# Order of TensorE's work at the end of a pair of heads, in an attention and feed-forward layer

**Profiler page.** How to read it: one execution, slowest core, us unless ns; L and a number is a source line. 1 busy time by engine, 2 the same in 40 slices (tenths; PEclk the granted TensorE clock), 3 DMA queues, 4 the chain that set the end, 5 groups by cost and what they waited for, 6 DMA issues and landing times.

```text
span 591.8 us, 21057 instructions
## 1 busy us (share of the span) xinstructions
PE 538.2 (91%) x8838; PEld 414.7 (70%) x8838; DVE 414.9 (70%) x1310; ACT 298.3 (50%) x860; POOL 277.2 (47%) x296
## 2 busy tenths in 40 slices
PE   5687999899999999999999999999999989999965
PEld 4465886677777777777776767687777767777744
DVE  6666758386867768586868585858686775858663
ACT  1427736455454637363645554645545372636442
POOL 6581007346463627272727373554646362725131
PEclk9599999999999999999999999999999999999979
DMA  8900019370615244352607080807061432500002
GB/s 300 359 4 1 2 34 425 142 296 28 246 80 207 118 153 172 112 214 69 255 26 299 3 323 3 320 6 298 26 248 78 179 146 95 230 12 2 2 2 73
DMA packets 19679, 82.65 MB, mean 140 GB/s; under 512 B 4736, under 2 KB 8960, under 8 KB 11008
## 3 DMA queue, kind: packets, MB, share of 16 engines
q1 hardware_dynamic: 19584, 81.29, 35.2%
HBM read 80.24 MB, written 1.05 MB: 137 GB/s over the span
## 4 chain that ended last, share of the span: by engine, by line
PE 62%; DVE 22%; issue 9%; ACT 5%; DMA 1%; SPq 0%; DVEq 0%; ACTq 0%
PE bank L594 11%; PE bank L577 10%; PE bank L462 8%; PE bank L444 8%; PE bank L547 6%; PE bank L569 5%; DVE s_neg L1000 3%; DVE c_g L1070 3%; PE bank L633 2%; PE bank L585 2%; PE bank L453 2%; DVE turned_o L1043 2%; ACT turned_o L790 2%; PE bank L615 1%; DVE c_p L1073 1%
## 5 line engine op out<-in xcount | busy, mean ns | idle before, releaser
L392 POOL TENSOR_TENSOR prob_pad<-prob_pad,rloc 128x384 f32<-128x384 f32 (+1 forms) x128 | 101.3, 800 | 250.5 <-DVE rloc L1034 247.0
L774 ACT ACTIVATE prob_pad<-s_neg,ncol 128x192 f32<-128x192 f32 (+1 forms) x256 | 111.7, 438 | 68.1 <-DVE ncol L1000 67.9
L790 ACT COPY turned_o<-bank 128x512 f32<-128x512 f32 (+1 forms) x128 | 64.8, 557 | 69.4 <-PE bank L569 69.3
L444 PE MATMUL bank<-xr_h,pw_h 128*128 128x512 f32 x192 | 79.1, 412 | 5.9 <-issue 4.3
L1039 DVE TENSOR_TENSOR acc<-acc,bank 128x512 f32<-128x512 f32 x64 | 44.0, 688 | 52.7 <-PE bank L594 52.7
L1000 DVE CUSTOM_DVE_ANT_0 s_neg<-bank,mask_l 128x192 f32<-128x192 f32 (+1 forms) x256 | 74.1, 344 | 6.3 <-PE bank L547 5.1
L462 PE MATMUL bank<-conv_w,kvb 128*32 128x64 f32 x4096 | 72.8, 221 | 4.5 <-issue 4.2
L444 PE MATMUL bank<-xr_l,pw_h 128*128 128x512 f32 x192 | 75.8, 395 | 0.0
L444 PE MATMUL bank<-xr_h,pw_l 128*128 128x512 f32 x192 | 75.6, 394 | 0.0
L462 PEld LDWEIGHTS bank<-conv_w,kvb 128*32 128x32 f32 x4096 | 61.0, 110 | 15.2 <-issue 13.0
L594 PE MATMUL bank<-out_w,turned_o 128*128 128x256 f32 x256 | 63.8, 392 | 2.1 <-DVE turned_o L1043 0.8
(11 more groups left out here) (159 smaller groups left out, 949.8 us busy)
## 6 DMA issues: line engine op xcount, KB each, us to landing
conv_w<-in_conv_dram SPq DMA_DIRECT2D x64, 1024.0 KB, 9.2
proj_w<-in_proj_dram SPq DMA_DIRECT2D x16, 384.0 KB, 3.6
raw<-in_w_dram SPq DMA_DIRECT2D x2, 1024.0 KB, 10.6
out_w<-in_L_attn_w_out_dram SPq DMA_DIRECT2D x16, 128.0 KB, 2.0
acc<-in_L_attn_inp_dram SPq DMA_DIRECT2D x4, 256.0 KB, 3.1
pos_T<-in_pos_dram SPq DMA_DIRECT2D x1, 1024.0 KB, 7.4
out_dram<-acc SPq DMA_DIRECT2D x4, 256.0 KB, 2.2
conv_b<-in_bias_dram SPq DMA_DIRECT2D x16, 16.0 KB, 12.0
```

The source lines that it names most:

```text
L392: pool.tensor_tensor(out=prob[:, b % 4, :, lo:KW], in0=prob[:, b % 4, :, lo:KW], in1=rloc[:, b].unsqueeze(2).broadcast_to([P, 2, KW - lo]) ...
L444: last = pe.matmul(ps[:], w[:, kt, j, :], x[:, kt, half * 512:half * 512 + 512], start=(n == 0), stop=(n == len(parts) - 1))
L774: act.activation(prob[:, b % 4, h, lo:KW], s_neg[:, b % 2, h, lo:KW], ACT.Exp, bias=ncol[:, b, h:h + 1], scale=-1.0, accum_out=lsum[:, b, ...
L790: act.copy(turned_o[:, 0, sub, lo:], p_pt[sub][:, lo:]).then_inc(pt_evac, 1)
```

**Timings so far.**

| what | value |
|---|---|
| time, median of 3 runs | 591.74 us (591.58 to 593.68) |
| the profiled execution's own time | 593.54 us |
| span of the profile | 591.8 us |
| PE (TensorE matmul) busy | 538.2 us, 91% |
| DVE (VectorE) busy | 414.9 us, 70% |
| ACT (ScalarE) busy | 298.3 us, 50% |
| POOL (GpSimd) busy | 277.2 us, 47% |
| mean granted clock of TensorE | 0.982 of full speed |

**Reference program.**

```python
q, k, v = jnp.split(x @ w_qkv, 3, axis=-1)               # 32 heads, 64 wide
kb = (k + k_pos).reshape(b, H, nc, 64, DH)                # vb likewise
ck = jnp.einsum('bhnti,hoit->bhno', kb, kc_w) + kc_b      # the convolution; cv likewise
comp = softmax(mask(q @ [mem_k, ck].T * SCALE)) @ [mem_v, cv]
local = softmax(mask(q @ [prev_k, k].T * SCALE)) @ [prev_v, v]   # blocks of 128 queries
out = (cw0 + cw1) * local + cw2 * comp
return out @ w_out
```

**Patch.** For all pairs but the last, the convolution's last group goes ahead of the transposes of step 3, and the first logits of the next pair go ahead of probabilities times V of step 3. No instruction is added or removed. The lists of the other engines are unchanged.

```diff
                 pv(2)
                 y(0)
                 y(1)
+                if prep:
+                    conv(nx, 48, CBS).then_inc(conv_done, 1)
                 turn_probs(3)
                 if prep:
-                    conv(nx, 48, CBS).then_inc(conv_done, 1)
+                    sims(p + 1, nx, 0)
                 pv(3)
-                if prep:
-                    sims(p + 1, nx, 0)
                 y(2)
                 y(3)
```

**Outcome.** Slower: a run takes 3.0% more time than it did.

| | before | after |
|---|---|---|
| time, median | 591.74 us | 610.08 us (608.50 to 610.72, 4 runs) |
| ratio, 95% interval | | 1.0295 (1.0258 to 1.0332) |
| profiled execution's own time | 593.54 us | 608.50 us |
| span of the profile | 591.8 us | 606.8 us |
| PE busy | 538.2 us, 91% | 539.2 us, 89% |

The kernel is slower by 18.3 us, beyond the upper end of the range. From the first TensorE work of the first pair (L604) to that of the last it is 473.9 us before and 488.8 us after, so 14.9 of the 15.0 us lie in the pair loop (worked out from the traces). TensorE's busy time is unchanged within 1 us, so the loss is waiting.

What follows compares the result with a forecast made beforehand. TensorE's list was taken to set the pair loop's pace, with a three-engine chain at each pair's end; 15 pairs times 1.03 us less a few hundredths gave about 15.1 us more, so 606.8 us, range 603.5 to 609.0.

Steps and rivals of the forecast that it cites:

- A chain through TensorE, ScalarE and VectorE bounds the pair's end: Pair's end: transposes 0.66 us, ScalarE's copies, probabilities times V 1.12 us, VectorE's copy 0.70 us, then the output product.
- the two fillers are nearly free in their old places: Pair's end: the convolution group lies over ScalarE's two copies, the next pair's logits (0.77 us) over VectorE's copy.
- The group ahead of the chain adds its full 1.03 us in each pair: Before step 3's transposes, which showed no wait for inputs: they start later by the full convolution group, 1.03 us.
- TensorE then idles 0.3 to 0.4 us before the product with V and about 0.75 us before the output product: Pair's end: logits alone fill ScalarE's 1.07 us of copies, nothing fills VectorE's copy; the same microsecond from the other side.
- Early logits start nothing early: VectorE's scores still stand behind its own copy; early logits only spare VectorE a short wait off the path.
- Nothing downstream absorbs the delay: Next pair's start follows the output product; the rival, slack at VectorE's compressed softmax, gave about 592 us, chance 0.03 (same).
- The sum of about 15.1 us: Pair loop: 15 pairs with a next pair, times 1.03 us less a few hundredths, so 606.8 us.
- a small wait that the group had left open: Pair's end before the change: a few hundredths of a microsecond, taken off the 1.03 us in each pair.

**Why the change costs 1.03 us in every pair, and what the prediction missed.**

The main cause: the convolution's last group, 1.03 us of TensorE work in each of 15 pairs, stood behind the transposes of step 3, where TensorE had to wait 1.1 us for ScalarE's copies in any case and the group took up all but 0.13 us of that wait. The change puts it ahead of the transposes, and the whole chain behind them (copies on ScalarE, probabilities times V, copy on VectorE, output product) starts later by its length. The stretch between the two output products grew from 3.70 to 4.73 us.

The table gives this stretch in one pair of each run's trace. "The logits" are those of the next pair, the other filler, which stood behind probabilities times V.

| what was run | stretch, us | times 15, beyond before | measured beyond before |
|---|---|---|---|
| before | 3.70 | | |
| the whole change | 4.73 | 15.5 | 18.3, 15.35 and 13.3 us in three measurements |
| the group alone moved | 4.73 | 15.5 | 15.85 us |
| the logits alone moved | 4.19 | 7.4 | 7.7 us |
| group cut to an eighth, order of before | 3.70 | 0 | -0.1 us, within the interval |
| group cut to an eighth, changed order | 3.95 | 3.8 | 3.45 us |

The prediction's points:

- A chain through TensorE, ScalarE and VectorE bounds the pair's end, and the two fillers are nearly free in their old places: shown for the group, by cutting it to an eighth in the order of before, which left the time at a ratio of 0.9989 (0.9970 to 1.0007). For the logits it rests on the trace alone; no run cut them.
- The group ahead of the chain adds its full 1.03 us in each pair: held. It was 1.03 us in the trace, and moving the group alone cost 15.85 us.
- TensorE then idles 0.3 to 0.4 us before the product with V and about 0.75 us before the output product: measured 0.46 and 0.79 us. Their sum is 1.25 us, of which 0.22 us was there before, so that 1.03 us is new.
- Early logits start nothing early, since VectorE's scores wait behind its own copy: held, up to a wait of 0.2 to 0.3 us that they spare VectorE; moved by themselves they cost 7.7 us, as they then hold back the product with V. With the group moved too they add nothing to be seen.
- Nothing downstream absorbs the delay: held. TensorE's waits for the compressed softmax were 11.2 us before and 11.3 us after.
- The sum of about 15.1 us, and with it 606.8 us and a top of 609.0 us: this is the step that failed. The measured difference was 18.3 us and the time 610.08 us. Two things in it were off. The full 1.03 us was lowered by a few hundredths for a small wait that the group had left open; the stretch grew by the whole 1.03 us (and the shortest pair by 1.04 us, 31.06 to 32.10), which makes 15.5 us. That is a few tenths. The larger part is a term that the sum put at nothing: how far one measurement lies from another. Three measurements of the change gave 18.3, 15.35 and 13.3 us, their mean 15.7, and the times 610.08, 607.29 and 606.18 us; the second and third lie inside the range. The mechanism shown above makes 15.5 us; no trace shows the further 3 us of the first measurement. Its two profiled executions differ by only 15.0 us, since the one of before lay 1.8 us above its median and the one of the changed kernel was the fastest of its four. The slowest executions in it span 609.0 us and were not profiled, so it stays open what they spent it on.

The record shows some of what makes executions of one kernel differ. Pairs don't all take the same time: added up over the 14 pairs behind the first, the time beyond the shortest pair was 4.5 us in the profile before, and 3.8, 2.1 and 0.7 us in three profiles of the changed kernel (worked out from the distances between pair starts). A part of it is plain in the chain of the kernel before, inside two convolution groups of one pair (start us, us, what):

```profile
484.03 0.60 issue
484.63 0.69 PE bank L462 x33
...
486.99 1.02 PE bank L462 x62
488.01 0.68 issue
488.69 0.27 PE bank L462 x2
```

TensorE stops in the middle of a group that waits for no other engine. Between 120 and 540 us the list of waits has 1.9 us of such stops in the profile before, and 1.1, 0.4 and none in the three of the changed kernel. They differ from one execution to the next by up to about 2 us and are not the change's doing, since the kernel before has the most of them; they make up less than half of the time beyond the shortest pair, and the rest stays open. The mean granted clock goes with the time too: in the second measurement of the changed kernel the execution with 0.986 took 605.19 us, that with 0.983 took 607.29 us, and the three with 0.980 took 606.36 to 608.87 us. The four of the first measurement had 0.977 to 0.980 and took 608.50 to 610.72 us. So the clock may be a part of the further 3 us and can't be all of it. Neither was tried by an experiment.

"Perfetto Trace Analysis" in the Trainium skill, section "Optimization Strategy", says to look for gaps on the engine that one optimizes for and to find what each of them waits for, and that a gap which repeats can mean that there is no SBUF or PSUM for the next tile. The first part is how this case is read. The repeating gaps of 0.46 and 0.79 us here came from the order of TensorE's list, with the same buffers as before.

**What to carry to other kernels.**

A filler is independent work put into another piece's wait. On an engine that works through its list in order it is worth what it covers: put it directly behind the instruction that starts another engine's work, as far as it fits into the wait there, and not ahead of that instruction. Here 1.03 us behind the transposes cost nothing and ahead of them 1.03 us in each pair, and 1.73 us behind them, in a wait of 1.1 us, cost 0.49 us. Price a move by where it stands in the chain, not by adding the prices of its parts: moving the group alone cost 15.85 us, moving the logits alone 7.7 us, and moving both 15.35 us. And give the range of a forecast the spread of whole measurements too, which for one and the same kernel came out between 13.3 and 18.3 us beyond the kernel before.

**What the runs showed of the hardware.**

TensorE stops inside a run of small matmuls with nothing on another engine that releases it, for up to 0.7 us within the pair loop from 120 us on and for up to 1.9 us in the first pair. Such stops of convolution groups summed to 4.2 us in the profile before and 3.5 us in that after. The traces show what they go with. Each of the 8 stops of 0.09 us or more in a convolution group before, and of the 7 after, ends 1.3 to 1.6 us behind the end of a packet of 16,384 bytes on DMA queue 8, which the profile calls "instruction" (worked out from the traces). The page of the kernel before, and that of the run with the group cut to an eighth in the order of before, have, in this order (packets, MB, share):

```profile
q8 instruction: 70, 1.15, 0.8%
q8 instruction: 63, 1.03, 0.7%
```

The second kernel has 840 matmul records and 840 weight loads less on TensorE (7998 of each against 8838), and seven of these packets less, so the queue carries TensorE's own instructions. That TensorE had run out of them when it stopped fits this, but no run changed it to find out.

The same product of 16 matmul records took 1.12 us in the chain when it started from a wait and 1.05 us when TensorE ran straight into it from other work.
